# Releasing the weights of experts 4 to 7 step by step in a mixture-of-experts and Mamba kernel

**Trace summary.** The page is one execution under the profiler, slowest core; times in us unless marked ns, Lnnn a source line. Parts: engine busy times, 40 slices in busy tenths (PEclk is TensorE's granted clock), DMA queues, the critical chain, the costliest instruction groups (busy, mean ns, idle before and its releaser), DMA issues.

```text
span 203.0 us, 3141 instructions; the slowest of 8 cores (188.6 to 203.0 us)
## 1 busy us (share of the span) xinstructions
PE 174.8 (86%) x1200; PEld 166.5 (82%) x1200; DVE 123.6 (61%) x240; ACT 102.8 (51%) x154; POOL 21.4 (11%) x24
## 2 busy tenths in 40 slices
PE   6899999988899997915892963899999989899994
PEld 6799999986789996905662952899899989899993
DVE  1547173422067899989946599997899733612212
ACT  3173528135698889934663871672960120333240
POOL 1554700010000000043000005000000101000000
PEclk9999888888888888875867676688888888899999
DMA  6999200000049950000008790000000000000000
GB/s 151 231 306 377 48 5 0 0 0 0 10 83 201 380 167 0 0 2 0 0 10 162 281 383 1 0 3 0 0 3 2 0 0 3 4 24 3 0 0 26
DMA packets 5582, 14.53 MB, mean 72 GB/s; under 512 B 640, under 2 KB 1216, under 8 KB 5568
## 3 DMA queue, kind: packets, MB, share of 16 engines
q1 hardware_dynamic: 5424, 14.08, 23.8%
q10 hardware_dynamic: 144, 0.26, 0.3%
HBM read 14.01 MB, written 0.33 MB: 71 GB/s over the span
## 4 chain that ended last, share of the span: by engine, by line
PE 75%; DVE 10%; ACT 6%; issue 6%; DVEq 1%; POOLq 0%; POOL 0%
PE oP L746 29%; PE yP L714 8%; PE hP L732 7%; PE hP L734 7%; PE hP L733 7%; PE front L659 4%; PE hP L695 3%; DVE state L593 2%; DVE prod L603 2%; PE front L663 2%; PE front L673 2%; DVE dBu L310 1%; PE yP L706 1%; PE front L668 1%; ACT L360 1%
## 5 line engine op out<-in xcount | busy, mean ns | idle before, releaser
L746 PE MATMUL oP<-w_sb,hT 128*128 128x128 f32 x512 | 69.9, 298 | 1.8 <-ACT hT L377 1.5
L746 PEld LDWEIGHTS oP<-w_sb,hT 128*128 128x128 f32 x512 | 67.3, 213 | 2.4 <-ACT hT L377 1.8
L377 ACT ACTIVATE hT<-hP 128x1024 f32<-128x1024 f32 x32 | 32.8, 1024 | 46.9 <-PE hP L734 40.3
L732 PE MATMUL hP<-lnT_hi,w_hi 128*128 128x256 f32 x128 | 40.3, 315 | 0.4 <-DVE lnT_lo L539 0.3
L733 PE MATMUL hP<-lnT_lo,w_hi 128*128 128x256 f32 x128 | 38.1, 298 | 0.0
L734 PE MATMUL hP<-lnT_hi,w_lo 128*128 128x256 f32 x128 | 38.1, 298 | 0.0
L593 DVE TENSOR_TENSOR_SCAN state<-dA,dBu 128x1024 f32<-128x1024 f32 x16 | 36.5, 2282 | 0.0
L625 DVE SCALAR_TENSOR_TENSOR x_sb<-oP,combine_w,x_sb 128x128 f32<-128x128 f32 x64 | 19.4, 344 | 27.5 <-PE oP L746 26.9
L360 ACT ACT_TABLE_LOAD x22 | 28.2, 1283 | 1.5 <-PEq L762 1.2
L732 PEld LDWEIGHTS hP<-lnT_hi,w_hi 128*128 128x128 f32 x128 | 27.0, 211 | 0.6 <-issue 0.4
L733 PEld LDWEIGHTS hP<-lnT_lo,w_hi 128*128 128x128 f32 x128 | 27.1, 212 | 0.0
(11 more groups left out here) (72 smaller groups left out, 100.8 us busy)
## 6 DMA issues: line engine op xcount, KB each, us to landing
b_all<-bc_scratch SPq DMA_DIRECT2D x8, 512.0 KB, 11.5
c_all<-bc_scratch SPq DMA_DIRECT2D x8, 512.0 KB, 11.7
w_sb<-in_w SPq DMA_DIRECT2D x8, 256.0 KB, 8.5
dA<-in_w SPq DMA_DIRECT2D x7, 256.0 KB, 8.3
small_sb<-in_small SPq DMA_DIRECT2D x1, 626.5 KB, 9.9
prod<-in_taps SPq DMA_DIRECT2D x1, 512.0 KB, 11.9
dA<-in_w ACTq DMA_DIRECT2D x1, 256.0 KB, 3.6
out<-x_sb SPq DMA_DIRECT2D x2, 128.0 KB, 1.8
```

The lines of the kernel that those rows point to most:

```text
L377: act.activation(hT[:, n % HT_BUFS], hP[:, n % H_BUFS], ACT.Gelu).then_inc(gelu_done, 1)
L732: pe.matmul(h, w1_hi[:, e, fs], hi, start=True, stop=False)
L746: ins = pe.matmul(oP[:, n % O_BUFS, t, :], hT[:, n % HT_BUFS, k, t * P:(t + 1) * P], w2_sb[:, e, k, :], start=k == 0, stop=k == KF - 1)
```

**Old kernel.**

| what | value |
|---|---|
| time, median of 3 | 205.23 us |
| the profiled execution's own time | 204.82 us |
| its span (core 6, the slowest) | 203.0 us |
| spans of the cores 0 to 5 | 188.6 to 192.8 us |
| spans of the cores 6 and 7 | 203.0 and 201.1 us |
| granted TensorE clock, mean: cores 0 to 5; 6 and 7 | 0.929 to 0.946; 0.820 |
| busy on core 6: TensorE, VectorE, ScalarE, GpSimd | 174.8, 123.6, 102.8, 21.4 us |
| chain that ended last: TensorE, VectorE, ScalarE | 75%, 10%, 6% |

**Computes.**

```python
x = x + 0.5 * ffn(layernorm(x))        # 8 experts, top 2
x = x + mamba(layernorm(x))            # 16 states, selective scan
x = x + 0.5 * ffn(layernorm(x))        # the same experts again

def ffn(x):                            # x: 16 x 256 x 128
    probs = softmax(x @ gate_w)
    combine = top-2 of probs, scaled to sum 1, else 0
    for i in range(8):                 # w1: 8 x 128 x 512, w2: 8 x 512 x 128
        h = gelu(x @ w1[i])
        acc = acc + combine[..., i] * (h @ w2[i])
    return acc
```

**Patch.** A wait is put ahead of the loads for experts 4, 5, 6 and 7. `h_full` is raised by one when TensorE has done the first layer of a step, so `e - 3` means the first layer of step `e - 4`. Everything behind in the queue (w2 of experts 3 to 7, the small weights, the taps) comes after these waits too.

```diff
             for e in range(E):
+                if e > 3:
+
+                    sp.wait_ge(h_full, e - 3)
                 if e:
                     sp.dma_start(w1_sb[:, e, :], w1[:, e, :]).then_inc(w1_in[e], 16)
                 if e == 2:
                     sp.dma_start(x_sb[:, first:], x[:, first:]).then_inc(x_in[1], 16)
                 if e:
                     sp.dma_start(w2_sb[:, e - 1], w2[:, e - 1]).then_inc(w2_in[e - 1], 16)
```

**Outcome.** Faster: a run takes 4.0% less time than it did.

The kernel with the change takes 197.20 us (median of 4, 195.91 to 197.97), the kernel before beside it 205.11 us (median of 4, 204.33 to 205.25). The ratio is 0.9602, 95% interval 0.9514 to 0.969: faster by 4%. The prediction was 205.5 us.

A forecast was written before the change was run, and what follows sets the result against it. TensorE was taken to bound the kernel, running without a gap from step 0's first layer until step 7. The sum was 205.2 + 0.3 = 205.5 us, range 204.0 to 207.0.

The forecast's parts named there:

- The step that failed: Slowest core's clock: fewer transfers beside first matmuls let it fall later than 16 to 18 us; 1 us won, 204.3 us.
- The stop at the second layer of step 1: TensorE waiting for GELU 1, delayed by expert 4's late w1: loses 0 to 0.7 us, some 0.3 in the middle.
- the estimate of 2.4 to 3.6: Load time in us of expert 4's w1 on a nearly empty queue, landing at 13.8 to 15.0 us.
- The small weights and the taps: 1.1 MB behind expert 7, at 26 to 28 us instead of 23; VectorE wants them at 26.2; should not matter.
- The slack of 5 us: Combine 4 on VectorE may be late by 5 us before it holds up the second layer of step 6.
- The sum without the clock: Whole kernel: 205.2 + 0.3 = 205.5 us, the 0.3 being TensorE's loss at the second layer of step 1.

**Why the prediction was wrong.**

**The main cause.** Before, the cores 6 and 7 fell to a granted clock of 0.81 at about 18 us and did not come back to 1.00 until about 176 us; with the change they did not fall. That is what made the kernel faster. In the profiled executions core 6 is 12.7 us shorter (203.0 to 190.3 us); the slowest core is then another, and 7.8 us are left of it. That this goes with the change, and not with the occasion alone, rests on running both side by side again, and counting the pairs of neighbouring cores (0/1, 2/3, 4/5, 6/7) that had fallen near 18 us. Each of the 11 executions of the kernel before had at least two such pairs (37 of 44) and took 205 us or more; one of 7 executions with the change had one (1 of 28). The medians were 202.47 against 207.15 us, a ratio of 0.977, since six more pairs fell late; the three executions without any fallen pair took 197.8 to 199.2 us. It is no law, though. In a series in which before had only 8 of 52 pairs down the change had 5 of 20, and nothing could be told apart; in one without such falls the medians were 198.08 us with the change and 197.58 us before. The order of the executions within a series is not on record, and so a drift of the chip between the two kernels is not excluded, only made unlikely by two measurements with the same outcome.

**The step that failed** is the one that priced the clock. The prediction kept the clock of the kernel before in its sum, and named as the way to a faster time, outside the sum, that "fewer transfers beside the first matmuls let the clock of the slowest core fall later", for 1 us and with a chance of 0.14 for faster. That the change could act through the clock was right; what was wrong was how much clock it could win, 1 us where 7.9 us were measured, and that it was kept out of the sum. (The 204.3 us given for this case is also neither 205.5 less 1 nor 205.2 less 1.) The table of before had the size: two cores at a mean clock of 0.820 and spans of 201 to 203 us, six at 0.929 to 0.946 and 189 to 193 us. A clock that falls a little later is worth 1 us; a clock that does not fall is worth the 10 us between those two groups. The prediction took the fall as certain and only its moment as open.

**The stop at the second layer of step 1**, made by the load of expert 4's w1 that is issued at 11.3 us in place of 4.6, was forecast at 0 to 0.7 us, 0.3 us in the middle, on the slowest core, core 6. There it was 0.1 us: the load took at most 2.9 us from its issue at 11.32 us to the copy at 14.25, inside the estimate of 2.4 to 3.6. On core 7 it took up to 4.2 us and TensorE waited 0.80 us, on core 0 it waited 1.09 us. The estimate held for the core it was made for, and not for all eight.

**The small weights and the taps** were to come at 26 to 28 us and to hurt no one. VectorE started on them at 27.8 to 31.5 us on the eight cores, 31.27 on core 3, where combine 4 then held TensorE up for 1.05 us; on cores 7 and 0 it was 0.46 and 0.21 us. The slack of 5 us was used up on three cores, one of them the slowest after the change, where the load of the taps is on the path to the end. That this would cost nothing missed by up to a microsecond.

**The sum without the clock** was +0.3 us. Measured where no pair fell: +0.5 us between the medians of all executions, and a ratio of 1.006 (1.0002 to 1.0117), some 1.2 us, between the executions that the interval takes. The sign was right. But the taps, held to cost nothing, cost up to 1.05 us on a core, so that 0.3 us came this near is in part luck. It has nothing to do with the outcome.

**How the change acts on the clock** is only partly settled. It thins the loads (the DMA engines' share over 10 to 18 us goes from 1.02 to 0.57 in the profiled executions) and it makes short stops of TensorE on some cores. In one series, with before at 24 of 28 pairs, only parts and variants of it ran: the gates one step earlier, with a share of 0.78 and TensorE standing still for 0.13 us on one core only, left 15 of 20 pairs fallen; ScalarE's copy of expert 5 put ahead of GELU 1, with loads untouched and stops of 0.1 to 2.4 us, had 9 of 24; the gate of expert 4 alone, with a share of 0.66, had 10 of 24; all gates with 1.5 MB of extra reads, at 0.65, had 7 of 24. Taken over 14 to 19 us the shares of these four are 0.81, 1.04, 0.87 and 0.90, and do not go with the falls. The change itself ran in another series, with a share of 0.53 and no stop on seven of eight cores in its trace, and had 1 of 28. So falls were fewer once with stops and untouched loads, and the change's thinning, with hardly a stop in its trace, went with nearly none; but stops of 0.7 to 3.4 us on every core did not prevent falls elsewhere (5 of 11 executions), and with the loads of experts 4 to 7 left out a core went to 0.81, for 15 us, at a share of 0.10. In the execution before itself the cores 0 to 3 had full loads and no stop and kept their clock beside cores 6 and 7 that lost it, so neither is enough by itself to explain one execution. What decides it, from core to core and from one series to the next, stays open. That the loads alone, at the change's timing and with no stop anywhere, would have the same effect was not tried.

The Trainium skill, page "TensorE: Matmul & The Clock Gate", section "Part 1: The HAM clock gate", tells of a peak-current limiter that takes a whole die to 13/16 of the clock once three of its cores run dense matmuls, and holds it while the load lasts. The level agrees: 13/16 is 0.8125, and the rows have 0.81. The whole die does not: before, cores 6 and 7 were at 0.820 while 4 and 5 of the same die had 0.929 and 0.946. Here the measurement decides: the fall took two neighbouring cores, and on core 6 it ended near 176 us with TensorE busy without a gap from 175 to 200 us.

**What to carry to other kernels.**

Look at the clock of each core before any wait: where some cores sit at 0.82 and others at 0.94, the gap between their spans (here 10 us of 203) can be the largest term there is, and here a change that only moved loads in the stretch before the fall went with its going away. Give such a switch its own price and chance instead of a small correction. And do not believe a gain that comes that way from one measurement: repeat both kernels side by side in several series and count the fallen cores. Against the kernel before, the median with the change stood at -4% and -2% where that ran at 205 and 207 us, at -0.5% where it seldom lost a pair of cores, which that series cannot tell from nothing, and at +0.3% where it lost none.

**What the runs showed of the hardware.**

- The granted clock fell to 0.81, between its levels of 1.2 and 2.4 GHz, on two neighbouring cores within 2 us of each other, and did not come back to 1.00 for some 160 us: on core 6 before it went to 0.50 between 89 and 131 us, where TensorE had little to do, and back to 0.81 each time. It came back to 1.00 at 176 to 180 us.
- How often this happens belongs to the occasion: the kernel before had it on 24 of 28, 8 of 52, 0 of 68 and 37 of 44 pairs. The second and the fourth of these series have the same chip number in their records and are ten minutes apart.
- It can also come late: with the change 6 pairs of 28 fell later, in the trace at 95 to 96 us on one pair and at 134 us on the other, and executions with late falls only took 202.5 to 202.8 us against 205 to 211 us with early falls.
- With the change, the 256 KB load of w1 4, issued at 11 to 13 us, took at most 2.8 to 4.2 us up to the copy that waited for it, by core of the same execution.
- Where TensorE was made to stop for 1.8 us or more between 14 and 19 us (GELU 1 behind the copy of expert 6), six cores went to 0.50 behind it, for 3 to 7 us.
